# Router gates of the first unit moved one turn later, two expert branches swapped, Wq permuted before bq

## What was changed

The gate logits of unit 0 are multiplied after the subtraction and the projection of turn 13, and no longer between the two halves of its logits. Their shift follows turn 13's VectorE work. Exponent and differences come in turn 14. The comparison `better` stands ahead of turn 14's maxima and `rank8` behind them; the rest (`gates_weigh`) stands ahead of turn 15's maxima, and the turning and copying of the gates are in turn 15. The logits lie in the other `bank_kv`. One residual tile moves from turn 14 to turn 15. In the last steps the first branch of expert step 17 comes ahead of the second branch of step 16, and the turning of unit 1's gates comes behind a `down`. At the start Wq is permuted before bq's copy, and one matmul that only keeps TensorE running is added before the queries.

```diff
-        WARM = (8, 1, 3, 4, 3)
+        WARM = (8, 1, 3, 4, 3, 1)
...
         def logit_bank(u):
-            return turned_bank(u)
+            return bank_kv[1] if u == 0 else bank_m
...
# GpSimd: differences (gates_compare) and lower half of the tokens
-                if i == 13:
+                if i == 14:
                     gates_compare(0)
...
-                if i == 13:
+                if i == 14:
                     lower_x(0)
...
# TensorE
             project(0, 1)
             turn_bq()
+            stay(bank_a[0], WARM[5])
             pe.wait_ge(wq_ready, 1)
             queries(0)
...
                 def between():
 
-                    if i == 13:
-                        gate_logits(0)
                     if k < NCAND:
                         count(s, k + 1)
...
-                if i == 14:
+                if i == 13:
+                    gate_logits(0)
+                if i == 15:
                     turn_gates(0)
...
-            for n in range(2, N_UP):
+            for n in range(2, N_UP - 1):
                 up(n, 0)
                 if n == 4:
                     turn_x1(1)
-                if n == 7:
-                    turn_gates(1)
                 if n > 2:
                     down(n - 2)
                 if n == 4:
                     gate_logits(1)
+                if n == 7:
+                    turn_gates(1)
+                if n == N_UP - 2:
+                    up(N_UP - 1, 0)
                 up(n, 1)
+            down(N_UP - 3)
+            up(N_UP - 1, 1)
             down(N_UP - 2)
             down(N_UP - 1)
...
# ScalarE
+            act.wait_ge(wq_in, 16)
+            act.activation(in_rows(wq_sb[:]), by_head_dim(wq_in_sb[:]), ACT.Copy).then_inc(wq_ready, 1)
             act.wait_ge(bq_done, 1)
             act.activation(bq_sb[:], bank_b[0][:, 0:1], ACT.Copy).then_inc(bq_ready, 1)
-            act.wait_ge(wq_in, 16)
-            act.activation(in_rows(wq_sb[:]), by_head_dim(wq_in_sb[:]), ACT.Copy).then_inc(wq_ready, 1)
...
-                if i == 13:
+                if i == 14:
                     exp_gates(0)
...
-                if i == 14:
+                if i == 15:
                     copy_gates(0)
...
# VectorE
-                if i == 13:
-                    gates_shift(0)
+                if i == 14:
+                    gates_better(0)
+                if i == 15:
+                    gates_weigh(0)
                 if i < TURNS:
                     maxima(i)
-                if i == 13:
+                if i == 14:
                     gates_rank(0)
-                    gates_weigh(0)
...
-                if 3 <= i <= TURNS and turn_of(i - 3)[1] % 2 == 1:
+                if 3 <= i <= TURNS and i != 14 and turn_of(i - 3)[1] % 2 == 1:
                     residual(turn_of(i - 3)[0], turn_of(i - 3)[1] // 2)
                     tile_moments(turn_of(i - 3)[0], turn_of(i - 3)[1] // 2)
+                if i == 15:
+                    residual(1, TILES - 2)
+                    tile_moments(1, TILES - 2)
+                if i == 13:
+                    gates_shift(0)
```

More of the change, by code:

```diff
@@ L705, in gate_logits @@
                     pe.wait_ge(x1t_ready, u + 1)
+                    pe.wait_ge(mask_ready, nth(SEQS - 1, NCAND))
                 else:
@@ L1127, in gate_chain, with gates_better @@
                 dve.wait_ge(gate_step, GATE_STEPS * u + at_)
-            def gates_rank(u):
+            def gates_better(u):
                 if u == 0:
@@ L1137, in gates_rank @@
                     dve.wait_ge(ahead_ready, u + 1)
-                gate_chain(u, dve.tensor_tensor(better[:].rearrange("p t e f -> p t (e f)"), ahead_by[:].rearrange("p t e f -> p t (e f)"),
-                                                tables["tie_at"].unsqueeze(1).to_broadcast([P, UT, EXPERTS ** 2]), ALU.is_gt), 2)
-                gate_chain(u, dve.tensor_reduce(rank8[:], better[:], AX_X, ALU.add), 3)
+                dve.tensor_tensor(better[:].rearrange("p t e f -> p t (e f)"), ahead_by[:].rearrange("p t e f -> p t (e f)"),
+                                  tables["tie_at"].unsqueeze(1).to_broadcast([P, UT, EXPERTS ** 2]), ALU.is_gt).then_inc(gate_step, 1)
+            def gates_rank(u):
+                dve.wait_ge(gate_step, GATE_STEPS * u + 2)
+                dve.tensor_reduce(rank8[:], better[:], AX_X, ALU.add).then_inc(gate_step, 1)
             def gates_weigh(u):
+                dve.wait_ge(gate_step, GATE_STEPS * u + 3)
                 gate_chain(u, dve.tensor_reduce(lsum[:], lexp[:], AX_X, ALU.add), 4)
@@ L1236, in _ @@
                 if n == 4:
+                    gates_better(1)
                     gates_rank(1)
```

## The program it belongs to

```python
q, k, v = (x @ W.T + b for W, b in ((Wq, bq), (Wk, bk), (Wv, bv)))   # 16 heads of 8
key_scores = x @ Wks + bks
masked = where(causal, key_scores, -inf)
idx = minimum(top_k(masked, 64), pos)             # the same keys for every head
out = softmax(q . k[idx] / sqrt(8)) @ v[idx]
x = layernorm(x + out @ Wo.T + bo)

scores = softmax(x @ gate_w.T)                    # 8 experts
top_scores, sel = top_k(scores, 2)
for e in range(8):                                # routed: input scaled by its score
    xe = where(sel == e, x * top_scores, 0)
    routed += (silu(xe @ w1[e]) * (xe @ w3[e])) @ w2[e]
shared = (silu(x @ w1s) * (x @ w3s)) @ w2s
x = layernorm(x + shared + routed)
```

## Where the time went without the edit

| what | value |
|---|---|
| median of 3 runs | 144.46 us (143.24 to 144.75) |
| profiled execution, its own time | 143.5 us |
| its span, slowest core (core 7) | 141.7 us |
| spans of the 8 cores | 136.7 to 141.7 us |
| mean granted TensorE clock of the cores | 0.940 to 0.981, core 7 0.969 |
| TensorE busy | 125.8 us, 89% |
| VectorE busy | 102.4 us, 72% |
| ScalarE busy | 58.8 us, 41% |
| GpSimd busy | 87.6 us, 62% |
| chain that ended last | PE 59%, DVE 21%, issue 9%, POOL 5%, ACT 4% |

### Its profile

One profiled execution on the slowest core, in us unless ns is written; L12 is line 12 of the kernel. 1 busy time (PEld: TensorE's weight loads), 2 busy tenths in 40 slices (PEclk: granted clock), 3 DMA queues, 4 the chain that ended last, 5 costly groups with the idle time before them and its releaser, 6 DMA issues.

```text
span 141.7 us, 4807 instructions; the slowest of 8 cores (136.7 to 141.7 us)
## 1 busy us (share of the span) xinstructions
PE 125.8 (89%) x1971; PEld 91.8 (65%) x1971; DVE 102.4 (72%) x257; ACT 58.8 (41%) x130; POOL 87.6 (62%) x109
## 2 busy tenths in 40 slices
PE   6989999987999999998882999999998999999630
PEld 2343456565776677766761787778976989888420
DVE  6335998886999779985699452485598448769971
ACT  3315455524455555569341135237934312231101
POOL 8933688677795699896993550066536525585231
PEclk9999999999999999999999559999999999999997
DMA  3801635642012222311000080034322403334102
GB/s 108 191 17 24 137 68 113 133 95 61 13 55 60 60 60 36 91 22 41 5 5 0 9 145 8 5 75 145 77 74 79 153 25 123 97 128 111 37 0 74
DMA packets 12888, 9.77 MB, mean 69 GB/s; under 512 B 6578, under 2 KB 10420, under 8 KB 12868
## 3 DMA queue, kind: packets, MB, share of 16 engines
q1 hardware_dynamic: 12292, 9.22, 25.7%
q10 hardware_dynamic: 576, 0.26, 0.8%
HBM read 7.77 MB, written 0.56 MB: 59 GB/s over the span
## 4 chain that ended last, share of the span: by engine, by line
PE 59%; DVE 21%; issue 9%; POOL 5%; ACT 4%; POOLq 1%; DVEq 0%; ACTq 0%
PE bank_b L541 18%; PE bank_a L541 12%; PE bank_kv L541 12%; PE bank_o L541 11%; DVE rowmax L1038 3%; PE bank_m L541 2%; DVE qbd_bf L1169 2%; DVE gated L1157 2%; PE bank_kv L579 2%; POOL qbd_bf L489 2%; DVE better L1138 2%; DVE rden L1044 1%; POOL maxmask L449 1%; DVE kt_lo L1009 1%; DVE kvs L1020 1%
## 5 line engine op out<-in xcount | busy, mean ns | idle before, releaser
L449 POOL TENSOR_TENSOR maxmask<-rowmax,mask 128x512 bf16<-128x512 f32 x28 | 28.7, 1045 | 13.7 <-PE bank_b L541 7.2
L489 POOL TENSOR_TENSOR qbd_bf<-qbd_bf,gate_b 128x512 f32<-128x512 f32 x15 | 19.8, 1321 | 24.6 <-ACT qbd_bf L924 24.5
L881 ACT ACTIVATE probs<-bank_b 128x512 f32<-128x512 f32 x32 | 17.4, 596 | 14.3 <-PE bank_b L541 14.3
L1038 DVE TENSOR_REDUCE rowmax<-bank_a 128x4 f32<-128x512 f32 x32 | 20.5, 681 | 2.8 <-PE bank_a L541 2.5
L924 ACT ACTIVATE qbd_bf<-gated 128x512 f32<-128x512 f32 x16 | 10.1, 630 | 24.4 <-DVE gated L1157 24.3
L541 PE MATMUL bank_b<-qbd_hl,kt_hi 32*128 32x256 f32 x128 | 16.9, 343 | 0.8 <-issue 0.4
L541 PEld LDWEIGHTS bank_kv<-w_sb,qbd_bf 128*128 128x128 f32 x108 | 14.3, 191 | 3.9 <-DVE qbd_bf L1169 2.9
L541 PE MATMUL bank_kv<-w_sb,qbd_bf 128*128 128x128 f32 x108 | 15.5, 279 | 1.3 <-DVE qbd_bf L1169 1.2
L541 PEld LDWEIGHTS bank_b<-qbd_hl,kt_hi 32*128 32x128 f32 x128 | 10.2, 194 | 5.9 <-issue 2.8
L1044 DVE RECIPROCAL rden<-bank_o 128x64 f32<-128x64 f32 x16 | 8.8, 549 | 5.4 <-PE bank_o L541 5.4
L541 PE MATMUL bank_a<-q_hl,w_hi 128*128 128x512 f32 x36 | 12.0, 414 | 0.0
(11 more groups left out here) (151 smaller groups left out, 289.0 us busy)
## 6 DMA issues: line engine op xcount, KB each, us to landing
gate_b<-gate_dram SPq DMA_DIRECT2D x16, 256.0 KB, 3.2
gate_b<-in_w SPq DMA_DIRECT2D x6, 192.0 KB, 3.4
qbd_hl<-q_hl SPq DMA_DIRECT2D x8, 112.0 KB, 2.3
w_sb<-in_w SPq DMA_DIRECT2D x3, 192.0 KB, 2.7
xt_sb<-in_x_t SPq DMA_DIRECT2D x2, 256.0 KB, 4.9
xn_sb<-in_x SPq DMA_DIRECT2D x2, 256.0 KB, 5.8
table<-in_consts SPq DMA_DIRECT2D x1, 386.0 KB, 6.0
out_y<-xn_sb SPq DMA_DIRECT2D x3, 128.0 KB, 1.8
```

What stands on the lines that cost most here:

```text
L449: pool.tensor_tensor(maxmask[:, i % 2, g], rowmax[:, i % 2, g].unsqueeze(2).to_broadcast([P, PAIRS, P]), mask_of(s, k).unsqueeze(1).to_bro ...
L489: pool.tensor_tensor(silu_g[:, n % 2, :], silu_g[:, n % 2, :], gate_of(n), ALU.mult).then_inc(scaled_ready, 1)
L881: act.activation(probs[:, i % 2, PER_BANK * g:PER_BANK * (g + 1)].rearrange("p h q -> p (h q)"), bank_b[g][:], ACT.Exp, scale=SCALE).then_ ...
L1038: dve.tensor_reduce(rowmax[:, i % 2, g], bank_a[g][:].rearrange("p (a j) -> p a j", a=PAIRS), AX_X, ALU.max).then_inc(max_ready, 1)
```

## On the chip

Faster: a run takes 3.7% less time than it did.

| what | before | after |
|---|---|---|
| median | 143.98 us (143.24 to 144.75, 4 runs) | 138.56 us (137.73 to 139.57, 4 runs) |
| ratio | | 0.963, 95% interval 0.952 to 0.973 |
| spans of the 8 cores, profiled execution | 136.7 to 141.7 us | 133.1 to 136.0 us |
| mean granted clock of the cores | 0.940 to 0.981 | 0.973 to 0.992 |

Measured again beside two experiments, the changed kernel took 138.62 us, ratio 0.971 (0.965 to 0.977). The change is faster by 3 to 4%; 1.6% was forecast (142.2 us).

The account below looks back on a forecast made before the run. VectorE was taken to set the pace around turn 14's maxima, TensorE right behind. Gap 1.7, clock 0.8 and start 0.1 us summed to 2.6, taken as 2.3, giving 142.2 us, range 140.2 to 144.6.

Parts of the forecast that it names:

- The direction: Whole kernel: faster by over 1% was given 0.62, within 1% 0.29, slower by over 1% 0.09.
- the place: From 71.51 to 75.59 us, ahead of turn 14's maxima: VectorE, not TensorE, sets the pace; TensorE idles 3.16 us.
- TensorE's clock: Behind turn 14's wait: granted clock 0.71 for 9.00 us costs up to 2.6 us; 0.8 counted as won.
- The start: Ahead of the first queries: at most 0.57 us waits for Wq, the added matmul takes most back; 0.1 us won.
- other cores may be less helped: Whole kernel: the 2.6 us summed for one core was taken as 2.3 us.
- The gap: Ahead of turn 14's maxima: of TensorE's 3.16 us of idle time, 1.7 us counted as won.
- The weighing ahead of turn 15's maxima: Turn 15: some 2.6 us of VectorE work ahead of its maxima holds TensorE again, for a shorter time.
- Gate rows that leave later cost nothing: After the gates: their rows leave later but are read some 10 us after, so no time is lost.
- The end: Last expert steps: the last gating starts with no wait for TensorE, so the swapped branch brings nothing.
- The strongest way to the other side: Ahead of the last maxima: weighing opens an equally long gap, clock drops, gates come late; about 146.0 us, no separate chance given.

## Looking back

### Why the prediction was wrong in size

It forecast 142.2 us (140.2 to 144.6), faster, and the kernel took 138.56 us against 143.98. The direction and the place were right. Under half of the gain was forecast (2.3 us of 5.4), and the term that was mis-sized most is TensorE's clock: 0.8 us counted, 2.8 measured on the slowest core. The start, put at 0.1 us, came to 1.1 there.

**The main cause.** In the kernel before, VectorE did all of unit 0's gates between the maxima of turns 13 and 14, TensorE idled 3.16 us, and late in that gap or up to 1.4 us behind it the granted clock fell from 1.00 to 0.50 on all eight cores (the 2.4 and the 1.2 GHz level), on one core for 13 us without a break. With the gates spread over two turns the longest waits of TensorE are 0.66 us, and the clock stayed at 1.00 on all eight. From turn 12's maxima to the first expert matmul a mean core took 16.47 us and not 20.80. When the old gap was left in place and only filled with 12 matmuls whose result nobody reads, the clock stayed up and this stretch took 18.52 us. So of the 4.33 us, 2.28 are the clock and 2.05 the shorter gap itself. With only the gates moved the kernel took 141.29 us against 144.44, ratio 0.983 (0.976 to 0.990).

- **The clock: 0.8 us were counted, of "up to 2.6". This is the step that failed.** Measured, against the kernel with the filled gap, were 2.8 us on the slowest core (from turn 14's maxima to the experts 10.64 us and 7.83), 2.3 on a mean core and 5.45 on the core with the lowest clock. So the 2.6 read from the clock of 0.71 was near; the cut to 0.8 was wrong. It took a shorter gap to keep only some of the loss away, but mostly the shorter gap kept the clock up altogether: with gaps of 3.16 us the clock fell on 8 of 8 cores, with one of 2.17 us on 5 of 8, and with longest waits of 0.66 us on 2 of 8 with the gates alone moved and on 0 and 1 of 8 in two executions of the whole change. The discount of 0.3 us for "other cores may be less helped" did no harm: the slowest core's span fell by 5.7 us, the kernel's time by 5.4 and the mean core's span by 4.3. The Trainium skill, "TensorE: Matmul & The Clock Gate", section "What's actually happening", says that a gate in front of the array passes half or all clock pulses depending on how busy it has recently been. The traces agree: 0.50 and 1.00 in the stretches.
- **The gap: 1.7 us of 3.16 were counted.** Turn 14's maxima came 1.86 us sooner after turn 13's (6.64 to 4.78), near the count. Uncounted was 0.92 us from the turn before (4.03 to 3.11): the 1.06 us of gate matmuls had stood between the two halves of turn 13's logits, ahead of its maxima. Given back are 0.51 and 0.24 us in the two stages behind, measured against the kernel with the filled gap, where the clock is full as well (3.54 to 4.05, and 4.29 to 4.53). The net is 2.05.
- **The weighing ahead of turn 15's maxima, some 2.6 us long, was to hold TensorE again.** It ran from 75.23 to 77.11 us, 1.9 us long, and TensorE waited 0.66 for it. The durations read before held the wait for another engine. `picked` (the scores of the chosen experts) took 0.99 us beside a GpSimd instruction and 0.23 when begun without one, the comparison `better` 0.94 and 0.42. The last product took 1.19 us in both kernels, each time beside GpSimd's lower half of the tokens, and 0.19 when that alone was put a turn later. That edit brought turn 14's maxima 1.0 us forward on every core and left 2.17 us of gap; the ratio was 0.997 (0.990 to 1.003). The Trainium skill, "SBUF — State Buffer", section "Who interferes with whom", says that a VectorE instruction with two SBUF inputs contends with a GpSimd instruction that reads SBUF, and that the later one waits for the other's end. The traces agree: the product took 1.19 us, ending with the GpSimd instruction, and 0.19 with that moved away.
- **Gate rows that leave later cost nothing: right.** VectorE's wait for the broadcast gates was 0.49 us before and 0.30 after.
- **The start: 0.1 us were counted.** The latest core reached its first maxima 1.0 us sooner, over nine profiled executions. On the slowest core of the two traces the queries come 0.24 us sooner, and the three idle matmuls behind them take 0.93 us instead of 1.49, so TensorE is at its full rate sooner; the prediction priced only the wait for Wq (0.57 us). The permuted weights and the added matmul were not tried apart. The start alone did not shorten the kernel (ratio 1.003, 0.995 to 1.010), and why isn't shown; with the start taken out of the whole change it took 140.76 us and not 138.62.
- **The end: nothing was expected of the swapped branch.** From the experts to the end the new order took 0.3 to 0.8 us more on a mean core. By the trace it is the other edit there: the turning of unit 1's gates behind a `down`, where TensorE waits 1.08 us and not 0.47. The two edits were only run together.
- **The strongest way to the other side, 146.0 us,** needed a second gap as long as the first. TensorE's wait there was 0.66 us. Part of this is that GpSimd no longer stood in the way of `picked`: had it taken 0.99 us again, the wait would have been some 1.4 us (an estimate, 0.66 and the 0.76 more), still no gap of 3.16.
- **What stays open.** The moved gates alone reached 0.983 and the whole 0.963, and 0.971 when it was run again. The gates with the start reached 0.986, the gates with the end 0.983. With the gates alone and with gates and start, the slowest core had lost 3.2 and 4.2 us in one stall between the maxima of turns 4 and 5, which no edit touches: a 16 KB block of instructions came late by DMA. No stall of over 1 us stood there on 16 cores of the whole. Why the block was not late in the whole change isn't shown.

### What to carry to other kernels

A TensorE gap of some 3 us has two prices: its own length and the lower clock behind it, which differs from core to core while the slowest core sets the time. Fill the gap with matmuls that nobody reads, once, to learn the second price before sizing a change that shortens it. Read a short VectorE instruction's duration only with GpSimd's row beside it; if the two end together, look for the same instruction elsewhere in the trace. Side work of another engine that fell between two steps of a pipeline did best here spread over turns, and laid behind what TensorE waits for. Where TensorE stands still and no semaphore holds it, compare the `instruction` rows of the DMA view with those of a core without the stall.

### What the hardware showed that was not expected

- Gaps of the same length (3.16 us) behind the same program left the clock at 0.50 for very different times: on one core it was under 1.00 only from 73 to 77 us, on another it was 0.50 from 73 to 86 us without a break.
- Whether the clock falls is not settled by the length of the gap alone: with 2.17 us of idle time the clock fell on 5 of 8 cores and stayed up on 3, in one execution, and with longest waits of 0.66 us it fell on 6 of 40 cores, for some 3 us each.
- TensorE can stop for up to 2.8 us between two matmuls of one group with no semaphore to wait for (7 of 8 done at 31.35 us, the last at 33.83). The place in the program is the same on different cores, and the length follows how late one 16 KB block of instructions comes: begun 2.9 us ahead of turn 4's maxima, no stall; begun 0.33 us behind them, 2.48 us.
- In the first microseconds the granted clock doesn't tell TensorE's rate. In the kernel before (core 7, 10.7 to 12.2 us) it read 1.00 while three matmuls of 512 columns took 1.49 us, 0.43 from one to the next; 11 such matmuls in the filled gap took 2.54 us, 0.22 from one to the next.
- Two small operands are no guarantee of a short VectorE instruction: a product of 128x32 took 0.19 us and, beside a GpSimd instruction, 1.19 us.
